# Two orders of work inside a four-stage transformer kernel: the value product of the second attention in stretches of four heads, and the split of the next rows earlier in the last layer's gated pass

### Which function is being tuned?

```python
def _L1_xattn_ref(x, latents, ..., Wq, Wkv, Wout):      # x: context 64x77x128, latents: rows 64x128x128
    ...
    heads, dim_head = (16, 64)
    q = lat @ Wq
    kv = concatenate([x, lat], axis=1) @ Wkv            # 205 keys
    dots = jnp.einsum('bhid,bhjd->bhij', q, k) * scale
    attn = jax.nn.softmax(dots, axis=-1)
    out = jnp.einsum('bhij,bhjd->bhid', attn, v)
    return out.transpose(0, 2, 1, 3).reshape(b, m, heads * dim_head) @ Wout

def _L1_ffn_ref(x, w_gate, w_up, w_down):               # 128 -> 384 -> 128
    x = act_qdq(x)
    up = act_qdq(x @ lpbq_dequant(w_up).T)
    gate = act_qdq(x @ lpbq_dequant(w_gate).T)
    sig = fixed_qdq_u16(jax.nn.sigmoid(gate))
    gate = act_qdq(gate * sig)
    o = act_qdq(gate * up)
    return o @ lpbq_dequant(w_down).T
```

### Which lines change?

In `attention1`, `weigh` is called in even steps only, six steps behind, and does two pairs of heads (four heads) in one call, with one increment of 2 on its semaphore. The odd steps have no value product. In `gate_and_up`, VectorE restores the rows of group g+2 after the rounding of chunk 0 of group g (before: after that chunk's peak), ScalarE makes their high part after the up codes of chunk 1 (before: chunk 2), and VectorE their low part after the peak of chunk 0 (before: after the gated product of chunk 2). The peak of a chunk comes one step behind its rounding.

```diff
@@ attention1, TensorE
             def weigh(m, s, p):
 
                 kept(pe, m, s)
+                kept(pe, m, s + 1)
                 if s % 4 == 0:
                     pe.wait_ge(v_kept, 4 * m + 2 + s // 2)
                     wait(pe, oT_ready, 2 * m + s // 4)
-                for k, (_, rows) in enumerate(BLOCKS):
-                    for e in range(2):
-                        mm = pe.matmul(NUM[64 * e:64 * e + 64, (s % 4) * P:(s % 4 + 1) * P], v[0:rows, p, k, 2 * s + e, :],
-                                       turnedP[0:rows, s % 4, k, e, :], start=(k == 0), stop=(k == 1))
-                mm.then_inc(av_done, 1)
+                for u in (s, s + 1):
+                    for k, (_, rows) in enumerate(BLOCKS):
+                        for e in range(2):
+                            mm = pe.matmul(NUM[64 * e:64 * e + 64, (u % 4) * P:(u % 4 + 1) * P], v[0:rows, p, k, 2 * u + e, :],
+                                           turnedP[0:rows, u % 4, k, e, :], start=(k == 0), stop=(k == 1))
+                mm.then_inc(av_done, 2)
@@ attention1, TensorE, step
                     lagging(late, n, s, 3, turn_probs)
-                    lagging(late, n, s, 5, lambda m, k: weigh(m, k, p if s >= 5 else q))
+                    if s % 2 == 0:
+                        lagging(late, n, s, 6, lambda m, k: weigh(m, k, p if s >= 6 else q))
@@ gate_and_up, VectorE
                 nc.vector.tensor_scalar(sig_codes[:, m % 2, :], sig[:, m % 3, :], 65536.0, None, ALU.mult).then_inc(rounded_ready, 1)
+                if m % 3 == 0 and has_second_next(g):
+                    restore(g + 2)
 
             def multiply(k, g, m):
                 dve.wait_ge(rounded_ready, k + 1)
                 nc.vector.tensor_tensor(gated[:, k, :], sig_codes[:, m % 2, :], gate[:, m % 3, :], ALU.mult).then_inc(gated_ready, 1)
-                if m % 3 == 2 and has_second_next(g):
-                    split(g + 2, m // 3)
 
             def peak(k, g, m):
                 dve.wait_ge(gated_ready, k + 1)
                 nc.vector.tensor_reduce(peaks[:, g, m % 3:m % 3 + 1], gated[:, k, :], AX.X, ALU.max, apply_absolute_value=True)
                 if m % 3 == 0 and has_second_next(g):
-                    restore(g + 2)
+                    split(g + 2, m // 3)
@@ gate_and_up, ScalarE
                 nc.scalar.activation(up[:, k, :], UP[m % 3][:, :], ACT.Identity, scale=scales["up"][1][:, :]).then_inc(up_ready, 1)
-                if m % 3 == 2 and has_second_next(g):
+                if m % 3 == 1 and has_second_next(g):
                     split(g + 2, m // 3)
```

### What did one profiled run look like?

One profiled execution on the slowest core, in us unless ns is written; L12 is line 12 of the kernel. 1 busy time (PEld: TensorE's weight loads), 2 busy tenths in 40 slices (PEclk: granted clock), 3 DMA queues, 4 the chain that ended last, 5 costly groups with the idle time before them and its releaser, 6 DMA issues. The chain is left out here.

```text
span 2658.7 us, 65010 instructions
## 1 busy us (share of the span) xinstructions
PE 2388.7 (90%) x20661; PEld 1974.7 (74%) x20661; DVE 1768.4 (67%) x4260; ACT 1475.1 (55%) x4173; POOL 800.2 (30%) x907
## 2 busy tenths in 40 slices
PE   1899998599997999999999999999999999887616
PEld 1677776577776888888888888888888888765516
DVE  4888886877775555655555565555555565567896
ACT  1566665322224666666666666666666666545865
POOL 0777776300001332323233233323323333250000
PEclk9999998599999999999999999999999999989868
DMA  5000000000000000000000000000000000000004
GB/s 135 18 14 14 14 14 4 0 1 0 0 0 4 6 5 5 4 4 5 5 5 5 5 4 4 5 5 5 5 5 4 4 5 4 5 0 0 0 0 127
DMA packets 54484, 29.64 MB, mean 11 GB/s; under 512 B 12529, under 2 KB 51954, under 8 KB 54434
## 3 DMA queue, kind: packets, MB, share of 16 engines
q1 hardware_dynamic: 49024, 25.02, 3.4%
q10 hardware_dynamic: 5410, 4.00, 0.7%
HBM read 20.61 MB, written 8.39 MB: 11 GB/s over the span
## 5 line engine op out<-in xcount | busy, mean ns | idle before, releaser
L1119 POOL TENSOR_TENSOR a_probs<-a_probs,a_rden 128x410 f32<-128x410 f32 x512 | 445.5, 870 | 1046.2 <-DVE a_rden L1141 1046.2
L1223 ACT ACTIVATE a_probs<-bank,a_negmax 128x205 f32<-128x205 f32 x1024 | 432.5, 427 | 498.9 <-DVE a_negmax L1135 490.7
L1135 DVE TENSOR_REDUCE a_negmax<-bank 128x2 f32<-128x410 f32 x512 | 297.3, 581 | 127.5 <-PE bank L50 119.7
L1176 DVE TENSOR_TENSOR a_g_lo<-bank,a_g_hi 128x512 fp32r<-128x512 f32 x256 | 177.1, 692 | 285.7 <-ACT a_g_hi L1251 225.2
L1318 PE MATMUL bank<-a_turned_probs,a_v 128*64 128x128 f32 (+1 forms) x4096 | 337.4, 285 | 0.2 <-ACT a_oT L1237 0.2
L1307 PE MATMUL bank<-ident,a_probs 128*128 128x128 f32 (+1 forms) x2048 | 307.9, 273 | 0.0
L1337 PE MATMUL bank<-a_kv,wq_wk 128*128 128x128 f32 x2048 | 296.3, 288 | 0.8 <-DVE a_kv L1164 0.8
L48 PE MATMUL bank<-a_kv_hi,a_g_hi 128*128 128x206 f32 x1024 | 294.1, 287 | 2.4 <-DVE a_g_lo L1176 2.4
L50 PE MATMUL bank<-a_kv_hi,a_g_lo 128*128 128x206 f32 x1024 | 282.2, 276 | 0.0
L49 PE MATMUL bank<-a_kv_lo,a_g_hi 128*128 128x206 f32 x1024 | 281.4, 275 | 0.0
L1337 PEld LDWEIGHTS bank<-a_kv,wq_wk 128*128 128x128 f32 x2048 | 247.8, 191 | 44.4 <-issue 43.4
(11 more groups left out here) (294 smaller groups left out, 5039.5 us busy)
## 6 DMA issues: line engine op xcount, KB each, us to landing
a_ctx<-in_ctx SPq DMA_DIRECT2D x128, 38.5 KB
x_parked<-x SPq DMA_DIRECT2D x64, 64.0 KB, 1.6
x<-x_parked SPq DMA_DIRECT2D x16, 256.0 KB, 2.9
out_x<-x SPq DMA_DIRECT2D x16, 256.0 KB, 2.4
a_mask<-in_mask SPq DMA_DIRECT2D x16, 154.0 KB, 2.5
gate_up_raw<-in_gate_up ACTq DMA_DIRECT2D x1, 768.0 KB
blockstart<-in_blockstart ACTq DMA_DIRECT2D x1, 512.0 KB
wq_by_dim<-in_wq ACTq DMA_DIRECT2D x1, 512.0 KB
```

What stands on the lines that cost most here:

```text
L1119: nc.gpsimd.tensor_tensor(probs[:, s % 4, :, :], probs[:, s % 4, :, :], rden[:, 2 * s:2 * s + 2].unsqueeze(2).to_broadcast([P, 2, J]), ALU ...
L1135: nc.vector.tensor_reduce(negmax[:, 2 * s:2 * s + 2], SCORES[s % 2][:, :].rearrange("p (h j) -> p h j", h=2)[:, :, 0:J], AX.X, ALU.max, ne ...
L1176: nc.vector.tensor_tensor(g_lo[:, 512 * c:512 * c + 512], GB[:, :], g_hi[:, 512 * c:512 * c + 512].bitcast(F32), ALU.subtract).then_inc(g_ ...
L1223: e = nc.scalar.activation(probs[:, s % 4, i, :], SCORES[s % 2][:, 256 * i:256 * i + J], ACT.Exp, bias=negmax[:, h:h + 1], accum_out=den[: ...
```

### How long did it take before?

| What | Value |
|---|---|
| TensorE matmul busy | 2388.7 us, 90% of the span |
| VectorE / ScalarE / GpSimd busy | 67% / 55% / 30% |
| 1500 to 1600 us (second attention): PE / DVE / ACT / POOL busy | 100.00 / 59.34 / 61.66 / 30.04 us, granted clock 1.00 |
| 2400 to 2490 us (around the gated pass): PE / DVE / ACT busy | 62.91 / 66.84 / 58.95 us, granted clock 0.92 |
| L1318, the value product | 4096 matmul instructions, 337.4 us busy, 285 ns each |
| L1736, the peak of a gated chunk on VectorE | 48 times, 679 ns each |
| L1754, the high part of a group on ScalarE | 16 times; idle ahead of it 17.3 us, waiting for the restored rows |

### Faster or slower?

New time over old: 0.975, so faster.

The kernel after takes 2593.2 us (median, 2592.5 to 2595.9), the kernel before 2660.2 us: a ratio of 0.975, 95% interval 0.9733 to 0.9767, so 67 us less. The profiled execution of after has a span of 2591.7 us, against 2658.7 us.

A forecast was written before the change was run, and what follows sets the result against it. The prediction took TensorE to bound the second attention, and a ring of VectorE and ScalarE work to set the gated pass's period. From 2660 us it took 51 for value stretches, added 3 for waits, took 7 for the gated pass: 2605 us (2590 to 2630).

The forecast's parts named there:

- TensorE bounds the attention.: Second attention: TensorE is busy for all of 1500 to 1600 us, VectorE and ScalarE about 60%.
- A value stretch costs 0.20 us beyond its work; 256 of them are 51 us.: Second attention: entering and leaving a value product costs 0.20 us (0.13 to 0.26); half of 512 go, saving 51 us.
- New waits cost 3 us.: Second attention: shorter odd steps leave the low query part some 0.25 us of slack; waits there add 3 us.
- the slack (0.94 us): Second attention: the low query part ends at 1509.31 and is wanted at 1510.25; some 0.25 us would be left.
- The gated pass gives 7 us.: Gated pass: earlier restore shortens each of 14 groups by 0.5 us, 7 us in all.
- the ring of VectorE and ScalarE: Gated pass: VectorE and ScalarE work sets the 7.0 us group period; one peak reduction, about 0.6 us, leaves it.
- ScalarE didn't bind first: Gated pass: ScalarE, with some 5.9 us of work a group, was claimed not to bind first.
- The sum.: Whole kernel: 2660 - 51 + 3 - 7 = 2605 us.
- The strongest way to the other side: Second attention, even steps: late low query part makes TensorE wait 0.3 us or more; about 2670 us; slower given 0.03.

### Why was the prediction right in direction and range, and where its terms were off?

The main cause: in the second attention TensorE is busy all the time, and each value product, whose weights have 64 columns, stands between stretches with weights of 128 or 77 columns. (A stretch is a row of like matmuls; its slot is the mean time from its start to the start of the next stretch, taken between 1000 and 2200 us.) Crossing these two borders, into such a stretch and out of it, costs TensorE about 0.31 us beyond the work. The change makes two pairs of heads share one stretch and so removes 256 of 512. The attention became 57.3 us shorter of the 67 us in all, net of new waits; with the attention's change alone the kernel took 2601.8 us instead of 2660.2. That the width of the weights is the cause was shown by taking it away: with value weights of 128 columns, merging the stretches gained nothing (2725.8 us merged, 2722.8 us apart, one run each), and with 64-column weights again, but both heads on one half of the bank, the cost stayed (2881.9 us, the weight loads idle 82.1 us ahead of the product as in the kernel before, against 0.5 us with 128 columns).

The Trainium skill, "TensorEngine Tiling (Array Packing)", Key Properties, says that a change of the tiling mode, unlike a change of tile within one mode, drains TensorE. The trace agrees with that rule: the first 64-column weight load starts only with its matmul, 0.16 us after the loads of the transposes have ended, and the load behind the product waits 0.17 us again; both gaps vanish with 128 columns. That a drain is what passes in those gaps is an inference from the page; the traces show the gaps and what removes them.

Step by step:

- **"TensorE bounds the attention."** Right. TensorE was busy for 100.00 of the 100 us from 1500 to 1600 us before and for 99.80 after, and the time that its stretches lost came off the span.
- **"A value stretch costs 0.20 us beyond its work; 256 of them are 51 us."** The mechanism was right, the size too low. For two steps (two pairs of heads) the slots say 0.324 us in three cases of four: before, twice 0.531 for the transposes and twice 0.590 for the product; after, 0.531 and 1.030, and 0.357 for the transposes of the odd step. In the fourth case, with the row transposes behind the product, it is 0.30 us. The mean of 0.318 us times 256 is 82 us. The fault was the pace of the work itself: the prediction took it from the queries (0.92 us for eight), a stretch that itself pays for following a value product (0.81 us for eight when that has 128 columns), and so counted 0.46 us for transposes that take 0.36 or 0.44 when no 64-column product follows. Going in was thus put at 0.07 us and was 0.17; coming out was put at 0.13 us and was 0.15.
- **"New waits cost 3 us."** Too low: 23 us. Without the step of the row transposes, the values slots of the odd steps grew from 0.774 to 0.846 us in the mean, in 192 steps, and the even scores from 0.655 to 0.690, in 256. Most of it sits in one place of the eight steps, the values of step 5 (0.81 to 0.99 us) and the scores of step 6 (0.66 to 0.76): ScalarE has, at the end of step 4, the copies of the probabilities and of the outputs ahead of the high part of the queries, so the low part ends just when step 6 wants it. The prediction read the slack (0.94 us) ahead of the scores of step 4, where ScalarE has less to do, and took it as that of all. Ahead of step 6 it was 0.77 us, and the odd step became 0.7 us shorter. With the output copy put behind the high part the kernel took 2574.2 us instead of 2593.2, 19 us less.
- **"The gated pass gives 7 us."** It gave 9.3 us by the trace, 8.6 us as the difference of two medians. The period of a group fell from 7.05 and 7.19 us by turns to 6.45 and 6.48, 0.65 us in the mean; 14 groups of that are 9.2 us. The peak reduction that leaves the ring of VectorE and ScalarE takes 0.68 us, so this fits the mechanism; that this one move did it, and not the other two, was not tested. ScalarE didn't bind first, but is near: it is busy for 47.9 of the 51.6 us of eight groups after.
- **The sum.** 82 - 23 = 59 us for the attention (57.3 by the trace) and 9 for the gated pass, against 48 and 7. The two large errors had opposite signs, 31 us of gain and 20 us of waits, and so the 2605 us came within 12 us of the 2593.2. That it came so near is luck in part.
- **The strongest way to the other side**, waits for the low query part in every even step, was real in kind: it came in one of four such steps, at about 0.3 us.

### What carries over to other kernels?

Where matmuls with narrow weights alternate with full ones on a busy TensorE, put the narrow ones together: read the price from the time between the start of the stretch ahead of them and their own start, and from the idle time of their weight loads, in both cases against a neighbour that touches no narrow stretch. And when steps are made uneven, look for the slack of each step of the period, not of one: an in-order engine with one copy more in one step sets the wait, and moving that copy was worth 19 us here.

### What did the runs show of the hardware that I had not expected?

- Two products of 64 columns on the two halves of the bank do run side by side: eight instructions hold TensorE for 0.59 us on two halves and 1.02 us on one, 220 us over the kernel. Running side by side saves more than the borders cost: with weights of 128 columns the borders are gone, but the eight instructions hold TensorE for 0.81 to 0.89 us, and the kernel took 2722.8 us, 63 us more than before.
- Weights of 77 columns (the second block of the transposes) next to 128 have no such border: where no 64-column product follows, the next stretch starts 0.36 to 0.44 us after the four transposes.
- TensorE's busy time on the page hides all of this: from 1500 to 1600 us PE is busy for 100.00 us before and 99.80 us after, and only the starts tell.
